# Graph attention layers regrouped: four heads a visit, score rows broadcast by DMA, the mask as fp32 in PSUM

## The diff under test

A GAT graph becomes six visits: three groups of four heads, each group visited for two halves of the neighbour tiles. The v rows are written by ScalarE to SBUF, stored to DRAM by DMA, and read back with a broadcast over the partitions, 1 MB a group, into SBUF. ScalarE turns the byte mask into fp32 in the four PSUM banks that held the broadcast rows. The sums use four 32-column tiles, and the denominators have their own 3-column matmuls in another bank, so that three groups share one turn back. Biases are added on GpSimd, which also scales the values, divides, and adds the residual. The gate is finished on ScalarE. The last two GAT layers run as one chain without drain and fill between them, their weights swapped on the way. In the attention layer the output bias moves from a matmul to GpSimd.

```diff
-            def broadcast_v(i, s, a):
-                nc.tensor.matmul(vbc[a % 4][:, :], sel[:, a, :], vparts[:, s, :], start=True, stop=True).then_inc(vbc_done, 1)
+                def v_to_dram(g, s):
+                    sp.wait_ge(vrow_ready, g + 1)
+                    for c in range(KC):
+                        sp.dma_start(vd[s, Q * c:Q * c + Q, :], vrow[32 * c:32 * c + Q, :]).then_inc(v_out, 16)
+                def v_load(g, s, q):
+                    sp.dma_start(vb[:, Q * q:Q * q + Q, :], vd[s, Q * q:Q * q + Q, :].partition_broadcast(P)).then_inc(v_in[q], 16)
+                def early_v(g, s):
+                    sp.wait_ge(v_out, 48 * (g + 1))
+                    at_least(sp, wts_ready, (g - 1) * VISITS + 4)
+                    v_load(g, s, 0)
+                    v_load(g, s, 1)
+                def late_v(g, s):
+                    at_least(sp, wts_ready, g * VISITS)
+                    v_load(g, s, 2)
...
-                for t in range(NT):
-                    for a in range(2):
-                        last = nc.tensor.matmul(acc[64 * a:64 * a + 64, :], vals[:, s, t, 2 * p + a, :],
-                                                wts[:, p % 2, a, t, :], start=t == 0, stop=t == NT - 1,
-                                                tile_position=(0, 64 * a))
+            def attend(i, s, v):
+                g, half_of = v // 2, v % 2
...
+                for tt in range(2):
+                    t = 2 * half_of + tt
+                    for q in range(Q):
+                        nc.tensor.matmul(acc[32 * q:32 * q + 32, :], vals[:, s, t, Q * g + q, :], wts[:, v % 2, tt, q, :],
+                                         start=t == 0, stop=t == NT - 1, tile_position=(0, 32 * q))
+                    for q in range(Q):
+                        last = nc.tensor.matmul(den[32 * q:32 * q + GROUPS, :], dden[:, s, t, Q * g + q, 2 - g:5 - g],
+                                                wts[:, v % 2, tt, q, :], start=g == 0 and t == 0,
+                                                stop=g == GROUPS - 1 and t == NT - 1, tile_position=(0, 32 * q))
+                last.then_inc(visit_done, 1)
...
-                    nc.tensor.matmul(bank[:, 0:D], onesb[:, :], brow[:, cols], start=True, stop=False)
...
+            def convert_mask(i, s, half_of, seen):
...
+                    last = nc.scalar.activation(mask[t][:, :], maskb[:, s, t, :], ACT.Copy)
...
                 def period(i, s, prev, nxt):          # TensorE; RING is the order of the tasks
+                    attend(i, s, 0)
+                    tasks(*RING[0:5])      # den, H0, bk0, bk1, bk2
+                    attend(i, s, 1)
+                    tasks(*RING[5:7])      # H1, H2
+                    attend(i, s, 2)
+                    tasks(*RING[7:13])     # H3, HT0, HT1, HT2, D, S
+                    attend(i, s, 3)
+                    tasks(*RING[13:15])    # Z0, C
+                    attend(i, s, 4)
+                    tasks(*RING[15:17])    # Z1, Z2
+                    attend(i, s, 5)
+                    tasks(*RING[17:21])    # Z3, T0, T1, T2
...
                 def period(i, s, prev, nxt):          # ScalarE
+                    tasks(*RING[0:5])
+                    copy_acc(i, 0)
+                    tasks(*RING[5:7])
+                    open_gate(i, s)
+                    if prev:
+                        exps(i - 1)
+                    tasks(*RING[7:12])
+                    copy_acc(i, 1)
+                    tasks(*RING[12:15])
...
             def weights(i, s, v):
...
+                for tt in range(2):
+                    t = 2 * half_of + tt
+                    for q in range(Q):
+                        last = nc.vector.scalar_tensor_tensor(out=wts[:, v % 2, tt, q, :], in0=vb[:, Q * g + q, :],
+                                                              scalar=ucol[:, s, t, Q * g + q:Q * g + q + 1], in1=mask[t][:, :],
+                                                              op0=ALU.max, op1=ALU.mult)
...
                 def period(i, s, prev, nxt):          # VectorE
+                    weights(i, s, 0)
+                    weights(i, s, 1)
+                    if prev:
+                        invert_dens(i - 1)
+                    if nxt == 2:
+                        stats(i + 2, s)
+                    weights(i, s, 2)
+                    weights(i, s, 3)
+                    if nxt == 2:
+                        neg_mean(i + 2)
+                    if prev:
+                        finish(i - 1, 1 - s)
+                    weights(i, s, 4)
+                    if nxt:
+                        dmax(i, s)
+                    weights(i, s, 5)
...
                 def period(i, s, prev, nxt):          # GpSimd
+                    if prev:
+                        scale_o(i - 1)
+                    skip_product(i, s)
+                    if nxt == 2:
+                        rsqrt(i + 2)
+                    skip_sum(i, s)
+                    if prev:
+                        result(i - 1, 1 - s, off)
+                    if nxt:
+                        add_h(i + 1, 1 - s)
+                        values(i + 1, 1 - s)
+                        bias_z(i + 1, 1 - s)
...
-            if "g2" in passes:
-                with eng.Fori(0, 2) as l:
-                    gat(l * B + B, l + 1, out, n - B)
+            gat(B, 2, B)
```

More of the change, by code:

```diff
@@ L42 @@
 E = D // H
-PAIRS = H // 2
+Q = 4
+GROUPS = H // Q
+VISITS = 2 * GROUPS
 MH = 6
@@ L47 @@
 NEG = -9000000000000000.0
[L48 to L57, removed]
+ROWS = 96
+DROWS = 2 * Q
+RING = (("den", 0), ("H", 0), ("bk", 0), ("bk", 1), ("bk", 2), ("H", 1), ("H", 2), ("H", 3), ("HT", 0), ("HT", 1),
+        ("HT", 2), ("D", 0), ("S", 0), ("Z", 0), ("C", 0), ("Z", 1), ("Z", 2), ("Z", 3), ("T", 0), ("T", 1), ("T", 2))
+NR = len(RING)
+TASK = {key: n for n, key in enumerate(RING[18:] + tuple(k for k in RING[:18] if k[0] not in ("den", "bk")))}
+NTASK = len(TASK)
+BACK = {("den", 0): 0, ("bk", 0): 1, ("bk", 1): 2, ("bk", 2): 3}
+NBACK = len(BACK)
 UNITS = MH * NT
@@ L75, with program @@
 CUT = 11
[L78 removed]
+AT_X = 16
+def program(nc, x, adj, adj_t, gat_w, gat_wsd, gat_bias, wq, wk, wv, wf, mha_bias, mha_bf, out):
     ctx = ExitStack()
@@ L244, in met, with at_least, over_nodes, loads @@
             eng.sem_inc(waits_met[eng.engine], 1)
-        def first_graphs_stored(eng, graphs, n):
-            if not isinstance(graphs, int) or graphs > 0:
-                eng.wait_ge(stored, (graphs - B + n) * 16 + 1)
-        def walk(eng, gat, mha):
[L256 to L262, removed]
-            if "g2" in passes:
-                with eng.Fori(0, 2) as l:
-                    gat(l * B + B, l + 1, out, n - B)
+        def at_least(eng, semaphore, value):
+            if not isinstance(value, int) or value > 0:
+                eng.wait_ge(semaphore, value)
+        def over_nodes(bias):
+            return bias[:, :].unsqueeze(1).to_broadcast([P, NT, D])
+        def loads(i, s):
+            return 8 * (i - s) + 16
+        def walk(eng, gat, mha):
+            gat(0, 1, 0)
+            mha(B)
+            gat(B, 2, B)
+        def gat_periods(eng, first, layers, pre, period, drain, new_layer, new_hbias):
+            pre(first)
+            period(first, 0, False, 2)
+            for layer in range(layers):
+                base = first + layer * B
+                period(base + 1, 1, True, 2)
+                with eng.Fori(0, B // 2 - 2) as j:
+                    for s in range(2):
+                        period(base + 2 + j * 2 + s, s, True, 2)
+                if layer < layers - 1:
+                    period(base + B - 2, 0, True, 2)
+                    new_layer(base + B, layer + 1)
+                    period(base + B - 1, 1, True, 2)
+                    period(base + B, 0, True, 2)
+                    new_hbias(base + B + 1, layer + 1)
+            end = first + layers * B
+            period(end - 2, 0, True, 1)
+            period(end - 1, 1, True, 0)
+            drain(end - 1, 1)
+        def bank_of(pos, s):
+            return ring[(s * NR + pos) % 2]
         def mha_units(eng, pre, at, drain):
@@ L336, in gat @@
[L336 to L348, removed]
@@ L350, in mha @@
-            def mha(src, before):
-                sp.dma_start(biasf[:, 0, 0:D], mha_bf).then_inc(m_bf_in, 16)
+                hbias_load(1 if first else 0)
+                zbias_load(1 if first else 0)
+                load_x(first, 0, 2)
+                v_to_dram(first, 0)
+                early_v(first, 0)
+                period(first, 0, None, True, 2, 3)
+                for layer in range(layers):
+                    base = first + layer * B
+                    period(base + 1, 1, 0, True, 3, 4)
+                    with sp.Fori(0, B // 2 - 3) as j:
+                        for s in range(2):
+                            k = 2 + j * 2 + s
+                            period(base + k, s, k - 1, True, k + 2, k + 3)
+                    period(base + 12, 0, 11, True, 14, 15)
```

(216 more changed lines are left out.)

646 lines of the change are left out of this document (261 added, 385 removed).

## The program it belongs to

```python
h = jnp.maximum(_layernorm(x), 0.0)
x = x + gat(h, adj, ...)            # layers 0, 2 and 3; layer 1 is masked softmax attention

def gat(feat_in, adj, W, b, w_src, w_dst, H_w, H_b):      # 12 heads of 32
    h = jnp.einsum('bnd,ade->bane', feat_in, W)
    th = jnp.tanh(h)
    attn = (th @ w_src) + swapaxes(th @ w_dst, 2, 3)
    attn = jnp.where(attn >= 0, attn, 0.2 * attn)
    attn = softmax(jnp.where(~adj[:, None], -999.0, attn), axis=-1)
    out = elu(concat_heads(einsum('banm,bame->bane', attn, h) + b))
    gate = jax.nn.sigmoid(feat_in @ H_w.T + H_b)
    return gate * out + (1.0 - gate) * feat_in
```

## Baseline

| | |
|---|---|
| time, median of 3 runs | 3660.9 us (3659.39 to 3662.44) |
| span of the profiled execution | 3662.9 us |
| TensorE matmul busy | 3512.7 us, 96% |
| VectorE busy | 2996.7 us, 82% |
| ScalarE, GpSimd busy | 1552.5 us, 42%; 1027.7 us, 28% |
| DMA | 137.28 MB, mean 37 GB/s |
| TensorE in 2400 to 3000 us (GAT, with the seam of layers 2 and 3) | 564.23 of 600 us |
| VectorE in the same stretch | 519.91 of 600 us |

### One profiled run, no edit

The page is one execution under the profiler, slowest core; times in us unless marked ns, Lnnn a source line. Parts: engine busy times, 40 slices in busy tenths (PEclk is TensorE's granted clock), DMA queues, the critical chain, the costliest instruction groups (busy, mean ns, idle before and its releaser), DMA issues.

```text
span 3662.9 us, 52061 instructions
## 1 busy us (share of the span) xinstructions
PE 3512.7 (96%) x15616; PEld 1777.6 (49%) x15616; DVE 2996.7 (82%) x5699; ACT 1552.5 (42%) x2914; POOL 1027.7 (28%) x742
## 2 busy tenths in 40 slices
PE   8999999997999999999998999999996999999997
PEld 4444444443555555555554444444442444444443
DVE  6999999995666676676665899999997799999998
ACT  3333333324665665665663333333331333333331
POOL 3332222321222222222223233232232322233221
PEclk9999999998999999999999999999998999999999
DMA  1111001102001001001001111011101010111100
GB/s 48 38 40 40 31 31 40 37 20 78 30 30 58 29 29 58 29 29 58 29 18 62 32 38 40 31 36 35 37 32 54 29 32 31 40 37 40 33 30 26
DMA packets 114534, 137.28 MB, mean 37 GB/s; under 512 B 5220, under 2 KB 113253, under 8 KB 114408
## 3 DMA queue, kind: packets, MB, share of 16 engines
q1 hardware_dynamic: 105608, 123.76, 10.3%
q10 hardware_dynamic: 8800, 12.21, 1.0%
HBM read 85.62 MB, written 50.33 MB: 37 GB/s over the span
## 4 chain that ended last, share of the span: by engine, by line
PE 70%; DVE 2%; issue 2%; ACT 1%; DVEq 0%; DMA 0%; POOL 0%; ACTq 0%; SPq 0%
PE bank L449 18%; PE bank L412 14%; PE bank L527 6%; PE bank L539 5%; PE bank L560 5%; PE bank L548 4%; PE bank L520 4%; PE bank L572 3%; PE bank L439 3%; PE bank L460 2%; PE bank L424 2%; PE bank L410 1%; DVE wts L917 1%; PE bank L403 1%; PE bank L419 1%
## 5 line engine op out<-in xcount | busy, mean ns | idle before, releaser
L917 DVE SCALAR_TENSOR_TENSOR wts<-bank,ucol,maskb 128x512 f32<-128x512 f32 x2304 | 1565.7, 743 | 100.5 <-ACT vals L664 79.0
L449 PE MATMUL bank<-wts,vals 128*64 128x512 f32 x4608 | 1057.5, 601 | 11.2 <-DVE wts L917 8.3
L412 PE MATMUL bank<-wcat,hnT 128*128 128x384 f32 x2304 | 812.1, 489 | 0.0
L449 PEld LDWEIGHTS bank<-wts,vals 128*64 128x64 f32 x4608 | 307.5, 137 | 621.4 <-issue 613.9
L412 PEld LDWEIGHTS bank<-wcat,hnT 128*128 128x128 f32 x2304 | 432.6, 192 | 229.7 <-issue 27.0
L677 ACT ACTIVATE accT<-bank 128x512 f32<-128x512 f32 x288 | 172.1, 598 | 717.9 <-PE bank L449 717.9
L1212 POOL TENSOR_SCALAR hn<-ex,rinv 128x512 f32<-128x512 f32 x384 | 265.6, 692 | 730.8 <-DVE rinv L1058 433.7
L1066 DVE COPY wts<-bank 128x512 f32<-128x512 f32 x384 | 260.4, 679 | 174.5 <-PE bank L548 173.7
L1162 POOL TENSOR_SCALAR gate<-gate 128x1536 f32<-128x1536 f32 x48 | 70.8, 1475 | 965.7 <-ACT gate L652 965.7
L776 ACT ACTIVATE ex<-o,nmax 128x512 f32<-128x512 f32 x384 | 275.8, 718 | 150.2 <-DVE nmax L1050 140.9
L1050 DVE CUSTOM_DVE_ANT_0 o<-bank,negm 128x512 f32<-128x512 f32 x384 | 263.7, 687 | 60.2 <-PE bank L539 41.3
(11 more groups left out here) (108 smaller groups left out, 4193.5 us busy)
## 6 DMA issues: line engine op xcount, KB each, us to landing
out<-res SPq DMA_DIRECT2D x64, 768.0 KB, 3.6
xin<-out SPq DMA_DIRECT2D x42, 768.0 KB, 4.6
maskb<-adj_t SPq DMA_DIRECT2D x48, 256.0 KB, 2.8
res<-out SPq DMA_DIRECT2D x16, 768.0 KB, 4.7
xin<-x SPq DMA_DIRECT2D x14, 768.0 KB, 4.5
xin<-out ACTq DMA_DIRECT2D x6, 768.0 KB, 6.1
maskb<-adj SPq DMA_DIRECT2D x16, 256.0 KB, 6.5
wcat<-gat_w ACTq DMA_DIRECT2D x3, 1152.0 KB
```

The lines of the kernel that those rows point to most:

```text
L412: last = nc.tensor.matmul(bank[:, 0:D], hnT[:, c, t * P:(t + 1) * P], wcat[:, c, cols], start=False, stop=c == KC - 1)
L449: last = nc.tensor.matmul(acc[64 * a:64 * a + 64, :], vals[:, s, t, 2 * p + a, :], wts[:, p % 2, a, t, :], start=t == 0, stop=t == NT - 1, ...
L917: last = nc.vector.scalar_tensor_tensor(out=wts[:, a // 2 % 2, a % 2, t, :], in0=vbc[a % 4][:, :], scalar=ucol[:, s, t, a:a + 1], in1=mask ...
```

## A guess before measuring

It took VectorE's about 40 us plus a 5 to 6 us stall to set a graph's 45 to 46 us: 180 us saved, seam 40, fills and drains minus 20, bias matmuls 10, giving 3,455 us, range 3,360 to 3,580.

## Timing with the edit

The kernel now needs 9.5% more time.

The changed kernel takes 4010.7 us (median of 4 runs, 4008.5 to 4013.7) against 3661.1 us: ratio 1.0955, 95% interval 1.094 to 1.0971. It is slower by 350 us.

A forecast was written before the change was run, and what follows sets the result against it.

The forecast's parts named there:

- TensorE falls to 42 or 43 us a graph: TensorE, GAT graph: from 49.4 us, without row broadcasts (4.6 us), bias matmuls and 8 of 52 transposes; weighted sums equal.
- the forecast's way to be slower: Weighted sums on TensorE: four 32-column tiles not streaming side by side, 176 ns an instruction, about 3,850 us; slower had chance 0.11.
- VectorE has about 40 us of work: VectorE, GAT graph: 32.6 us of weights plus statistics, two finishing passes and maximum; division and value scaling go to GpSimd.
- The one new wait is for the v rows, 5 to 6 us a graph: VectorE after visit 5: about 11 us of ScalarE passes, copy, DRAM write and load, of which 5 to 6 us stall it.
- the 2.5 us for the write to DRAM: Term of the v rows' wait: storing them to DRAM, about 2.5 us, before the first megabyte returns in about 5.5 us.
- The time of a graph is VectorE's work and that wait: GAT graph: VectorE's about 40 us plus the 5 to 6 us stall make 45 to 46 us.
- The maximum stays behind visit 4: VectorE's queue: the maximum still follows visit 4, so only visit 5, about 5.4 us, hides what hangs on it.
- A graph 3.8 us shorter: GAT layers: 48 graphs each 3.8 us shorter, 180 us saved.
- Seam and attention layer: Joined seam saves some 40 us, longer fills and drains give back about 20, second layer's bias matmuls are worth 10.

## Review

### Why the prediction was wrong

The forecast was 3,455 us, faster by 206 us; the change took 4010.7 us, slower by 350.

**The main cause.** A GAT graph takes 58.0 us in place of 50.0 because a ring of waits through all four engines now sets its time, and VectorE's part of the ring stands behind GpSimd. VectorE works its queue in order and waits 5.6 us a graph for rstd, the layer norm's scale for graph i + 2, which GpSimd makes only after the gate's product. Then its small steps with two SBUF operands last until the GpSimd sum beside them ends: nmr, the norm's shift, 3.42 us, and dm, made from the maximum of the D score rows, 1.29 us, where both take about 0.16 us alone. So the maximum is late, ScalarE empties D's PSUM bank late, and TensorE idles 9 us a graph before Z0, the first tile of the gate's product, which goes into that bank. With GpSimd's order changed (rstd first, the gate's product and the skip sum behind the residual's sum) and dm's slope given as a per-partition scalar, and nothing else, the kernel took 3589.6 us and TensorE idled 1.5 us a graph there: 421 us, more than the whole loss, came back. Neither half does it alone. With rstd made early but the product and the sum left beside VectorE's two finishing passes the kernel took 3995.0 us, since these grew from 1.75 and 1.76 to 3.65 and 4.92 us. With the skip sum moved and the slope as a scalar, but the wait for rstd kept, it took 3849.4 us.

The Trainium skill, "SBUF — State Buffer", section "Who interferes with whom", says that a VectorE instruction with two SBUF inputs contends with a GpSimd instruction that reads SBUF, calls the shared ports an exclusive lock, and says that issue order decides who blocks. By that rule nmr and dm, which start after the GpSimd sum, run only when it has ended; the trace agrees, since each ends within 0.02 us of it. The same section says that a VectorE instruction with at most one SBUF input, outside the 2-port modes, does not contend; the weight instruction, which reads one tensor from SBUF and one from PSUM, took 740 ns, against 743 before.

Point by point:

- **TensorE falls to 42 or 43 us a graph.** Too low. In the kernel of 3589.6 us it is busy 370.6 of 400 us, 46 us a graph. The kernel before has it busy all of its 50.0 us (100 of the 100 us from 2200 to 2300), so 4 us came off, less than was counted for the row broadcasts alone; which part was counted too high no run separates. The sums do stream four side by side: eight instructions start every 0.86 us, 107 ns each. So the forecast's way to be slower, 176 ns each, was not what happened, though the kernel did end slower.
- **VectorE has about 40 us of work.** Right, apart from what GpSimd holds: 298.5 us of busy time in 400 us are 43 us a graph, of which nmr and dm held too long are 4.4.
- **The one new wait is for the v rows, 5 to 6 us a graph.** The wait is there, 4.0 us, and it is worth nothing: with the v tiles loaded from the input in place of the stored rows, which leaves v out of the weights, the kernel took 4008.4 us. TensorE reached that visit's sums later than VectorE in any case. Of the wait's terms no row shows the 2.5 us for the write to DRAM by itself; write and first load together took 7.0 us in the graph shown, from ScalarE's last v row at 2703.6 to VectorE's visit at 2710.6, where 8 had been counted.
- **The time of a graph is VectorE's work and that wait.** This is the step that failed. The sum took VectorE's 40 us of work and added one wait on it. It never followed where VectorE's queue stands still for GpSimd, whose busy time the change raises from 28% to 42% of the span, nor that Z0 shares D's bank. The ring is 58 us long, and no engine was full: 84% was the highest.
- **The maximum stays behind visit 4.** Seen, but priced only for the v rows. Moved ahead of visit 4 alone, it gave 144 us (3866.8 us), through TensorE's idle time.
- **A graph 3.8 us shorter.** Not there even with the ring opened: in the kernel of 3589.6 us a graph takes 49.1 us, 0.9 us less than before, and the kernel stays 135 us above the forecast. The rest of the gain came from the seam.
- **Seam and attention layer.** What the last two GAT layers take beyond 32 graphs fell from about 108 us (1708.1 less 32 times 50.0) to about 71 us in the changed kernel (1926.7 less 32 times 58.0), some 37 us, where 40 less 20 had been counted. The attention layer gave 4 us, not 10.

Not taken apart by runs: how the 161 us of the collisions divide between nmr and dm, and how much of the 421 us is TensorE's clock rather than the waits. For the clock the traces give an estimate: the first six products and two transposes after the idle time take 3.74 us in the changed kernel and 2.20 us in the one of 3589.6 us, 1.5 us a graph, some 74 us of the 421.

### What to carry to other kernels

Work moved to an engine with idle time is free only if nobody on the critical ring waits for it in order. List for each engine the waits in the order of its queue, follow the ring once round, and take its length, not the fullest engine's busy time. When work goes to GpSimd, look for VectorE steps with two SBUF tensors that will run beside it, however small they are; give a small operand as a per-partition scalar where that is possible, and place GpSimd's long operations where VectorE reads PSUM or a single tensor.

### What the runs showed of the hardware that was not expected

- A 128x4 step of VectorE took 3.42 us, and a 96x1 step up to 2.96 us, beside a 128x1536 GpSimd operation; 0.16 us without one. As a tensor-scalar instruction with a per-partition scalar the 96x1 step took 0.21 us beside the same kind of operation.
- The blocking goes both ways: with VectorE's two finishing passes beside it GpSimd's 3.45 us sum took 4.88 us, and the passes 3.65 and 4.92 us in place of 1.75 and 1.76, each operation of one engine running after the other engine's.
- TensorE came back from 9 us of idle time at a mean granted clock of 0.58 over the next 3.7 us, a mixture of its levels of 1.2 and 2.4 GHz, and from 4.6 us of idle time (the kernel of 3849.4 us) at 0.50 over the next 5.0 us; after an idle time of 1.6 us the same six products and two transposes were granted 1.00 and took 2.2 us, not 3.7. So the wait cost TensorE time a second time.
- The broadcast loads of 1 MB took 4.2 to 14.5 us from issue to landing, with a median of 8.3 us, where 5.5 had been worked out from 256 and 768 KB. In the same kernel the 768 KB loads of the input on that queue rose from 4.6 to 10.9 us, so 8.3 us is not the price of one load alone.
